# Layer norms of a fused macaron block: two of four token tiles scaled by ScalarE with a bias formed by GpSimd, the other two by VectorE

## Chip, core and metric

One core of one Trainium2 chip runs one kernel launch. The metric is the device time of that core in microseconds (us), as the median of the runs. Engines are named as in the profile: PE (TensorE matmuls), PEld (its weight loads), DVE (VectorE), ACT (ScalarE), POOL (GpSimd), SP (SyncE, which here only issues DMAs). All arithmetic of the kernel is fp32.

## What is computed

The input is x of shape 8 x 1024 x 256: 8 batches of 1024 tokens. Six residual steps follow one another, and each begins with a layer norm without gain or offset over the 256 features of a token:

```python
def _layernorm(x, axis=-1, eps=1e-05):
    m = jnp.mean(x, axis=axis, keepdims=True)
    v = jnp.var(x, axis=axis, keepdims=True)
    return (x - m) / jnp.sqrt(v + eps)

x = x + 0.5 * _L0_ffn_ref(_layernorm(x), ...)    # token-shifted gated feed-forward
x = x + _L0_attn_ref(_layernorm(x), ...)         # chunked linear attention, 16 heads of 16
x = x + 0.5 * _L0_ffn_ref(_layernorm(x), ...)
x = x + 0.5 * _L1_ffn_ref(_layernorm(x), ...)    # dense layer + routed low-rank experts
x = x + _L1_attn_ref(_layernorm(x), ...)         # causal softmax attention with rotary positions
x = x + 0.5 * _L1_ffn_ref(_layernorm(x), ...)
```

## The kernel before

Each batch is cut into two chunks of 512 tokens, and a chunk into four tiles of 128 tokens (a tile has its tokens on the 128 partitions and 256 features along them). Work is written as three kinds of streams that one function, weave, interleaves for every engine by the same list of ticks:

- the front of chunk c of batch b (streams q = 0 and 1): feed-forward, linear attention, feed-forward, expert layer, and the q, k, v projections, with five layer norms per chunk;
- the tail (streams q = 2 and 3): output projection of the softmax attention and the last expert layer, with one layer norm per chunk;
- the core: the softmax attention. At core tick u PE multiplies the transposed scores of unit u + 1 (tscore, L766, two matmuls into two banks), ACT takes the exponentials of unit u (L1311, two instructions), POOL cuts the causal diagonal (L1459), PE multiplies probabilities and values (values, L785), and PE and DVE also compute the row maxima of a later group (score L751, reduced on DVE by L1105 and L1108).

A batch's front overlaps the core of the batch before it and the tail of an earlier one. Every engine executes its instructions in the order in which weave writes them, so an instruction that waits for a semaphore holds up all that stands behind it on its engine. tscore's two score banks are used again by the next unit: PE may not start L766 of unit u + 2 before ACT has finished the exponential of unit u + 1 that reads the same bank (semaphore exp_done).

There are 5 x 2 x 8 + 2 x 8 = 96 layer norms. Each is spread over the engines like this, with tick numbers counted from the norm's first step:

- tick 0, DVE, ln_dve: four bn_stats (L820) and four bn_aggr (L823) leave mean and variance of the four tiles in mv;
- tick 1, POOL, ln_pool: variance plus epsilon (L1328), then to the power -0.5 into rstd (L1330), for all four tiles at once;
- tick 2, DVE: four tensor_scalar (L829), (x - mean) * rstd, one per tile, after a wait for rstd; each raises semaphore xn;
- tick 3, PE, ln_pe: after xn has counted four, eight transposes (L498) into two banks;
- tick 4, ACT, ln_act: two copies of these banks into SBUF (L1130), from which the layer's matmuls read.

On ACT nothing of the norm stands before tick 4; ln_act begins with four idle ticks. At each tick the core's exponentials come ahead of the streams' work on ACT.

## Time and profile before

| | us |
|---|---|
| median of 3 runs | 2897.83 |
| lowest and highest of these | 2895.37, 2906.7 |
| the profiled execution, whole | 2895.98 |
| its span in the trace | 2894.2 |

Busy shares of the span: PE 90%, PEld 60%, DVE 64%, ACT 43%, POOL 26%. Mean granted TensorE clock: 0.942 of full speed.

Busy shares tell how full an engine is, not whether the others wait for it. For that the profile has the waits (which engine was idle, until what ended it), and the timeline, which lists instructions in order of time with the idle time of the engine just before each in brackets. Times of places in the trace are counted from the start of the span.

### The profile page before, as it was taken

How to read it: one execution, taken by the hardware profiler on the slowest of the kernel's cores; microseconds unless marked ns; L12 is line 12 of the kernel's file. 1: busy time of each engine (PE TensorE's matmuls, PEld its weight loads, DVE VectorE, ACT ScalarE, POOL GpSimd, SP SyncE). 2: the span in 40 equal slices, each digit the busy share in tenths (PEclk: the TensorE clock that was granted, in tenths of full speed). 3: DMA queues.
4: the chain of work that ended last, by engine and by line, in shares of the span. 5: the costliest groups of instructions: out<-in, count | busy, mean ns of one | idle time of the engine just before them, and what ended most of it. 6: DMA issues, size and time to landing. Idle time of an engine off the chain costs nothing.

```text
span 2894.2 us, 45502 instructions
## 1 busy us (share of the span) xinstructions
PE 2596.9 (90%) x15278; PEld 1724.5 (60%) x15278; DVE 1851.5 (64%) x5534; ACT 1230.1 (43%) x2802; POOL 749.9 (26%) x1283
## 2 busy tenths in 40 slices
PE   4884899989999999999999999999999999988886
PEld 3562566556666666566665666566665666655544
DVE  5543667766677567766676665775677666766642
ACT  1321244444444444444444444444444444444452
POOL 2321232223222332223322232222322233221111
PEclk8996799989999999999999999999999999999998
DMA  2014012411233112422044113331134221443211
GB/s 61 1 44 128 13 41 61 136 37 34 59 105 100 40 42 69 128 57 58 19 114 129 34 34 63 101 100 40 42 77 124 53 57 29 106 113 81 64 38 48
DMA packets 137423, 193.97 MB, mean 67 GB/s; under 512 B 49439, under 2 KB 111214, under 8 KB 127854
## 3 DMA queue, kind: packets, MB, share of 16 engines
q1 hardware_dynamic: 131808, 190.89, 26.2%
q8 instruction: 129, 2.11, 0.3%
q10 hardware_dynamic: 5390, 0.18, 0.1%
q14 instruction: 96, 0.79, 0.1%
HBM read 122.34 MB, written 67.63 MB: 66 GB/s over the span
## 4 chain that ended last, share of the span: by engine, by line
PE 70%; DVE 20%; DMA 4%; issue 2%; POOL 1%; ACT 1%; SPq 1%; DVEq 0%; ACTq 0%; POOLq 0%
PE bank L785 8%; PE bank L766 8%; PE bank L751 7%; PE bank L588 5%; DVE bank L1105 4%; PE bank L679 4%; PE bank L568 4%; PE bank L528 4%; PE bank L537 4%; PE bank L693 4%; PE bank L519 3%; PE bank L498 2%; PE bank L623 2%; DVE stats L820 2%; PE bank L634 2%
## 5 line engine op out<-in xcount | busy, mean ns | idle before, releaser
L1311 ACT ACTIVATE pexp<-bank 128x512 f32<-128x512 f32 (+3 forms) x1536 | 677.0, 498 | 581.8 <-PE bank L766 581.5
L1105 DVE CUSTOM_DVE_ANT_0 bank<-bank,maskneg 128x256 f32<-128x256 f32 (+3 forms) x1024 | 484.6, 510 | 288.5 <-PE bank L751 286.1
L751 PE MATMUL bank<-stk,stq 128*128 128x512 f32 (+3 forms) x1536 | 503.1, 393 | 107.0 <-DVE mxa L1105 36.8
L766 PE MATMUL bank<-stq,stk 128*128 128x512 f32 (+3 forms) x1536 | 553.0, 432 | 33.1 <-ACT pexp L1311 28.2
L766 PEld LDWEIGHTS bank<-stq,stk 128*128 128x128 f32 x1536 | 270.9, 197 | 312.8 <-ACT pexp L1311 174.0
L1108 DVE TENSOR_REDUCE mxa<-bank 128x1 f32<-128x512 f32 x512 | 348.5, 685 | 143.6 <-PE bank L751 140.2
L1459 POOL TENSOR_SCALAR_AFFINE_SELECT pexp<-pexp 128x256 f32<-128x256 f32 x512 | 214.0, 425 | 749.4 <-ACT pexp L1311 749.4
L751 PEld LDWEIGHTS bank<-stk,stq 128*128 128x128 f32 x1536 | 282.3, 200 | 190.3 <-issue 126.7
L785 PE MATMUL bank<-pexp,vsm 128*32 128x512 f32 (+3 forms) x3072 | 347.9, 526 | 8.4 <-POOL pexp L1459 8.0
L1377 POOL TENSOR_SCALAR_AFFINE_SELECT arena<-arena 128x512 f32<-128x512 f32 x128 | 79.8, 647 | 393.0 <-ACT arena L1213 393.0
L588 PE MATMUL bank<-arena 32*128 32x256 f32 x1024 | 152.7, 417 | 9.4 <-DVE arena L912 6.1
L1328 POOL TENSOR_SCALAR varep<-mv 128x4 f32<-128x4 f32 x96 | 22.5, 234 | 468.9 <-DVE mv L823 468.9
L1130 ACT COPY xnT<-bank 128x512 f32<-128x512 f32 x160 | 88.3, 600 | 126.2 <-PE bank L498 125.9
L519 PE MATMUL bank<-arena,wk 128*128 128x256 f32 x512 | 137.5, 417 | 5.0 <-DVE arena L853 4.9
L498 PE MATMUL bank<-ident,arena 128*128 128x128 f32 x768 | 114.7, 298 | 30.3 <-DVE arena L829 29.3
L588 PEld LDWEIGHTS bank<-arena 32*128 32x128 f32 x1024 | 92.6, 193 | 65.8 <-issue 47.7
L785 PEld LDWEIGHTS bank<-pexp,vsm 128*32 128x32 f32 x3072 | 62.8, 110 | 112.8 <-issue 90.5
L498 PEld LDWEIGHTS bank<-ident,arena 128*128 128x128 f32 x768 | 98.1, 154 | 49.9 <-DVE arena L829 34.1
L519 PEld LDWEIGHTS bank<-arena,wk 128*128 128x128 f32 x512 | 105.8, 211 | 36.5 <-issue 12.3
L537 PE MATMUL bank<-wv,arena 128*128 128x256 f32 x512 | 122.5, 383 | 1.0
L528 PE MATMUL bank<-wr,arena 128*128 128x256 f32 x512 | 122.8, 383 | 0.1
L1433 POOL TENSOR_TENSOR arena<-arena 128x1024 f32<-128x1024 f32 x32 | 75.8, 2368 | 171.0 <-DVE arena L1027 171.0
(186 smaller groups left out, 4056.8 us busy)
## 6 DMA issues: line engine op xcount, KB each, us to landing
stq<-q_halves SPq DMA_DIRECT2D x128, 256.0 KB
arena<-rope_table SPq DMA_DIRECT2D x8, 2048.0 KB
q_halves<-arena SPq DMA_DIRECT2D x32, 512.0 KB, 2.8
k_halves<-arena SPq DMA_DIRECT2D x32, 512.0 KB, 2.8
stk<-k_halves SPq DMA_DIRECT2D x64, 256.0 KB
stk<-k_halves SPq DMA_DIRECT2D x128, 128.0 KB
v_rows<-arena SPq DMA_DIRECT2D x16, 544.0 KB, 4.1
vsm<-v_rows SPq DMA_DIRECT2D x16, 544.0 KB, 3.9
```

The source lines that it names most:

```text
L498: last = nc.tensor.transpose(bk[:, t * P:(t + 1) * P], src[:, t, k * P:(k + 1) * P], ident[:])
L519: last = mm(bk[:, m * D:(m + 1) * D], wk0[:, k, m * P:(m + 1) * P], xmA[:, h, k], start=k == 0, stop=k == KT - 1)
L528: last = mm(bk[:, i * D:(i + 1) * D], xmB[:, p, k, i * P:(i + 1) * P], wr0[:, k], start=k == 0, stop=k == KT - 1)
L537: last = mm(bk[:, i * D:(i + 1) * D], kact[:, p, k, i * P:(i + 1) * P], wv0[:, k], start=k == 0, stop=k == KT - 1)
L588: last = mm(bks[i][:, k * D:(k + 1) * D], khT[rows, k, j * P:(j + 1) * P], qbd[rows, j % 2, k], start=k == 0, stop=k == KT - 1, skip_group ...
L751: last = mm(bk[:, col:col + n], stq[b_][:, h % 2, qb * P:(qb + 1) * P], stk[b_][:, h % 2, k0:k0 + n], start=True, stop=True)
L766: mm(ps(j)[:, 0:n], stk[b_][:, j, kb * P:(kb + 1) * P], stq[b_][:, j, (c + 1) * CH - n:(c + 1) * CH], start=True, stop=True).then_inc(s["t ...
L785: last = mm(ps(2)[HP * j:HP * (j + 1), CH - n:CH], vsm[:, kb, at:at + HP], pexp[:, (u - 1 + j // 2) % NPX, j % 2, 0:n], start=kb == 0, sto ...
L1105: last = nc.vector.tensor_tensor_reduce(out=sc, in0=sc, in1=maskneg[:, CH - n:CH], scale=1.0, scalar=LOWEST, op0=ALU.add, op1=ALU.max, acc ...
L1108: last = nc.vector.reduce_max(dst, sc, AX)
L1311: nc.scalar.activation(pexp[:, u % NPX, j, 0:n], ps(j)[:, 0:n], ACT.Exp, scale=DK ** -0.5).then_inc(s["exp_done"], 1)
L1459: nc.gpsimd.affine_select(out=v, in_=v, compare_op=ALU.is_ge, fill=0.0, base=0, pattern=[[0, 2], [1, P]], channel_multiplier=-1).then_inc( ...
```

## The change

Two of the four scaling instructions of each norm move from DVE to ACT. ACT computes x times a per-partition scale plus a per-partition bias, so POOL now also forms the bias, minus mean times rstd, and writes it over the mean in mv: one instruction negates the four means (ahead of L1328's work), a last one multiplies by rstd. The semaphore rs counts three per norm. DVE's two remaining instructions use the same bias (multiply, then add). ln_act keeps two idle ticks, waits for rs, scales tiles 2 and 3, and idles for two ticks more. PE's and SP's instructions stay as they are.

```diff
-                    nc.vector.wait_ge(s["rs"][q], 2 * norms(q, b, n) + 2)
-                    for t in range(4):
-                        nc.vector.tensor_scalar(dst[:, t], xs[:, t], mv[:, q, t, 0:1], rstd[:, q, t:t + 1], ALU.subtract,
-                                                ALU.mult).then_inc(s["xn"][q], 1)
+                    nc.vector.wait_ge(s["rs"][q], 3 * norms(q, b, n) + 3)
+                    for t in range(2):
+                        nc.vector.tensor_scalar(dst[:, t], xs[:, t], rstd[:, q, t:t + 1], mv[:, q, t, 0:1], ALU.mult,
+                                                ALU.add).then_inc(s["xn"][q], 1)
...
-                def ln_act(q, b, n):
-                    yield from idle(4)
+                def ln_act(q, b, n, dst):
+                    yield from idle(2)
+                    nc.scalar.wait_ge(s["rs"][q], 3 * norms(q, b, n) + 3)
+                    for t in range(2, 4):
+                        nc.scalar.activation(dst[:, t], xq(q)[:, t], ACT.Identity, bias=mv[:, q, t, 0:1],
+                                             scale=rstd[:, q, t:t + 1]).then_inc(s["xn"][q], 1)
+                    yield from idle(2)
...
                     nc.gpsimd.wait_ge(s["ln"][q], 8 * norms(q, b, n) + 8)
+                    nc.gpsimd.tensor_scalar(mv[:, q, :, 0], mv[:, q, :, 0], -1.0, None, ALU.mult)
                     nc.gpsimd.tensor_scalar(varep[:, q], mv[:, q, :, 1], EPS, None, ALU.add).then_inc(s["rs"][q], 1)
-                    nc.gpsimd.wait_ge(s["rs"][q], 2 * norms(q, b, n) + 1)
+                    nc.gpsimd.wait_ge(s["rs"][q], 3 * norms(q, b, n) + 1)
                     nc.gpsimd.tensor_tensor(rstd[:, q], varep[:, q], mhalf[:], ALU.pow).then_inc(s["rs"][q], 1)
+                    nc.gpsimd.wait_ge(s["rs"][q], 3 * norms(q, b, n) + 2)
+                    nc.gpsimd.tensor_tensor(mv[:, q, :, 0], mv[:, q, :, 0], rstd[:, q], ALU.mult).then_inc(s["rs"][q], 1)
```

ACT around the third norm of chunk 1 (the trace's place near 1448 us), before: pexp is the exponentials' output, bank0 the score banks, wide a small tile of the expert router.

```order
L1311 ACTIVATE pexp<-bank0 128x512 [waits t_ps,pv_done]
L1311 ACTIVATE pexp<-bank0 128x512 [waits t_ps]
L1311 ACTIVATE pexp<-bank0 128x512 [waits t_ps,pv_done]
L1311 ACTIVATE pexp<-bank0 128x512 [waits t_ps]
L1242 ACTIVATE wide<-wide 128x16 [waits es0]
L1311 ACTIVATE pexp<-bank0 128x384 [waits t_ps,pv_done]
```

The same place after the change (the exponentials are L1316 there, the router's step L1247):

```order
L1316 ACTIVATE pexp<-bank0 128x512 [waits t_ps,pv_done]
L1316 ACTIVATE pexp<-bank0 128x512 [waits t_ps]
L1130 ACTIVATE arena<-x,mv,rstd 128x256 [waits rs1]
L1130 ACTIVATE arena<-x,mv,rstd 128x256
L1316 ACTIVATE pexp<-bank0 128x512 [waits t_ps,pv_done]
L1316 ACTIVATE pexp<-bank0 128x512 [waits t_ps]
L1247 ACTIVATE wide<-wide 128x16 [waits es0]
```

The two scalings, with their wait for rs, stand between two pairs of exponentials that followed one another before.

ACT around the fifth norm of chunk 1 (near 1530 us), before; ypv is the copy of the attention's sums out of PSUM:

```order
L1311 ACTIVATE pexp<-bank0 128x384 [waits t_ps,pv_done]
L1311 ACTIVATE pexp<-bank0 128x384 [waits t_ps]
L1317 COPY ypv<-bank1 128x512 [waits r_full,pv_done]
L1311 ACTIVATE pexp<-bank0 128x384 [waits t_ps,pv_done]
L1311 ACTIVATE pexp<-bank0 128x384 [waits t_ps]
```

and after:

```order
L1316 ACTIVATE pexp<-bank0 128x384 [waits t_ps,pv_done]
L1316 ACTIVATE pexp<-bank0 128x384 [waits t_ps]
L1322 COPY ypv<-bank1 128x512 [waits r_full,pv_done]
L1130 ACTIVATE arena<-x,mv,rstd 128x256 [waits rs1]
L1130 ACTIVATE arena<-x,mv,rstd 128x256
L1316 ACTIVATE pexp<-bank0 128x384 [waits t_ps,pv_done]
L1316 ACTIVATE pexp<-bank0 128x384 [waits t_ps]
```

Here too the pair stands directly ahead of the next unit's exponentials.

POOL at the third norm of chunk 1, before:

```order
L1414 TENSOR_SCALAR narrow<-narrow 128x4 [waits es0]
L1416 TENSOR_TENSOR narrow<-narrow,mhalf 128x4 [waits ep0]
L1328 TENSOR_SCALAR varep<-mv 128x4 [waits ln1]
L1330 TENSOR_TENSOR rstd<-varep,mhalf 128x4 [waits rs1]
L1459 AFFINE_SELECT pexp<-pexp 128x2x128 [waits exp_done] x4
```

and after:

```order
L1422 TENSOR_SCALAR narrow<-narrow 128x4 [waits es0]
L1424 TENSOR_TENSOR narrow<-narrow,mhalf 128x4 [waits ep0]
L1333 TENSOR_SCALAR mv<-mv 128x4 [waits ln1]
L1334 TENSOR_SCALAR varep<-mv 128x4
L1336 TENSOR_TENSOR rstd<-varep,mhalf 128x4 [waits rs1]
L1338 TENSOR_TENSOR mv<-mv,rstd 128x4 [waits rs1]
L1467 AFFINE_SELECT pexp<-pexp 128x2x128 [waits exp_done] x4
```

The causal selects of the core stand behind four small instructions instead of two.

## Rows read from the trace of the kernel before

**Rows 1.** The page's busy shares, and its line of granted clock (tenths) in 40 slices.

```profile
PE 2596.9 (90%) x15278; PEld 1724.5 (60%) x15278; DVE 1851.5 (64%) x5534; ACT 1230.1 (43%) x2802; POOL 749.9 (26%) x1283
...
PEclk8996799989999999999999999999999999999998
```

**Rows 2.** Waits of PE, whole span: waiting line, releaser: us, times, longest.

```profile
PE bank L751 <- DVE mxa L1105: 36.8, 34, 2.2
...
PE bank L498 <- DVE arena L829: 29.3, 8, 6.8
PE bank L766 <- ACT pexp L1311: 28.2, 43, 1.5
```

**Rows 3.** Groups by line: form and count | busy us, mean ns | idle before, releaser.

```profile
L829 DVE TENSOR_SCALAR arena<-x,mv,rstd 128x256 f32<-128x256 f32 x320 | 112.8, 414 | 10.3 <-POOL rstd L1330 9.2
...
L1144 ACT ACTIVATE arena<-xnT,mu 128x512 f32<-128x512 f32 x64 | 43.8, 752 | 0.1
L1157 ACT ACTIVATE arena<-arena 128x512 f32<-128x512 f32 x64 | 40.0, 632 | 0.0
...
L1238 ACT ACTIVATE arena<-arena 128x256 f32<-128x256 f32 x32 | 13.5, 422 | 45.0 <-DVE arena L972 45.0
...
L1330 POOL TENSOR_TENSOR rstd<-varep,mhalf 128x4 f32<-128x4 f32 x96 | 100.1, 1043 | 8.0
...
L1328 POOL TENSOR_SCALAR varep<-mv 128x4 f32<-128x4 f32 x96 | 22.5, 234 | 468.9 <-DVE mv L823 468.9
```

**Rows 4.** Timeline, third norm of chunk 1: start, us, engine, line, what [idle before].

```profile
1448.37 1.08 ACT L1311 ACTIVATE pexp<-bank 128x512 f32<-128x512 f32 x2 [0.16 <-PE bank L766]
...
1449.36 1.04 POOL L1330 TENSOR_TENSOR rstd<-varep,mhalf 128x4 f32<-128x4 f32 x1
...
1451.50 1.01 PE L766 MATMUL bank<-stq,stk 128*128 128x384 f32 x2
...
1453.26 0.77 PE L751 MATMUL bank<-stk,stq 128*128 128x256 f32 x2 [0.32 <-DVE mxa L1105]
```

**Rows 5.** Timeline, fifth norm of chunk 1.

```profile
1529.42 0.91 ACT L1311 ACTIVATE pexp<-bank 128x384 f32<-128x384 f32 x2
...
1530.66 0.23 POOL L1328 TENSOR_SCALAR varep<-mv 128x4 f32<-128x4 f32 x1 [4.73 <-DVE mv L823]
1530.97 1.04 POOL L1330 TENSOR_TENSOR rstd<-varep,mhalf 128x4 f32<-128x4 f32 x1
...
1531.37 0.47 PE L751 MATMUL bank<-stk,stq 128*128 128x512 f32 x1 [1.80 <-DVE mxa L1105]
...
1532.97 0.80 PE L766 MATMUL bank<-stq,stk 128*128 128x256 f32 x2
```

**Rows 6.** Timeline, second norm of the next batch's chunk 0.

```profile
1615.76 1.04 POOL L1330 TENSOR_TENSOR rstd<-varep,mhalf 128x4 f32<-128x4 f32 x1
...
1617.10 1.09 ACT L1311 ACTIVATE pexp<-bank 128x512 f32<-128x512 f32 x2 [1.02 <-PE bank L766]
...
1617.97 0.77 PE L766 MATMUL bank<-stq,stk 128*128 128x512 f32 x2
...
1619.96 0.47 PE L751 MATMUL bank<-stk,stq 128*128 128x512 f32 x1 [1.23 <-DVE mxa L1105]
```

**Rows 7.** Timeline, fourth norm of chunk 1.

```profile
1486.42 1.09 ACT L1311 ACTIVATE pexp<-bank 128x512 f32<-128x512 f32 x2 [0.58 <-PE bank L766]
...
1486.96 1.05 POOL L1330 TENSOR_TENSOR rstd<-varep,mhalf 128x4 f32<-128x4 f32 x1
...
1490.34 1.03 PE L766 MATMUL bank<-stq,stk 128*128 128x512 f32 x2
```

**Rows 8.** Timeline, tail norm of chunk 0, and a norm of the first batch.

```profile
1596.35 0.47 PE L751 MATMUL bank<-stk,stq 128*128 128x512 f32 x1 [0.52 <-DVE mxa L1105]
...
183.84 1.38 DVE L829 TENSOR_SCALAR arena<-x,mv,rstd 128x256 f32<-128x256 f32 x4 [1.11 <-POOL rstd L1330]
185.27 1.97 PE L498 MATMUL bank<-ident,arena 128*128 128x128 f32 x8 [5.80 <-DVE arena L829]
```

**Rows 9.** Stretches: PE, PEld, DVE, ACT, POOL busy (instructions), granted clock, DMA share, GB/s.

```profile
1532.50:1535.90 3.40, 3.40 (x16) 2.73 (x13) 2.79 (x10) 0.94 (x3) 0.66 (x2) 0.50 0.00 0
```

More of the change, by code:

```diff
@@ L1133, in ffn_act @@
                 def ffn_act(c, b, f):
-                    yield from ln_act(c, b, 2 * f)
+                    yield from ln_act(c, b, 2 * f, xns)
                     xT_ready(nc.scalar, c, b, 2 * f)
@@ L1177, in lin_act @@
                 def lin_act(c, b):
-                    yield from ln_act(c, b, 1)
+                    yield from ln_act(c, b, 1, xns)
                     yield
@@ L1234, in exp_act @@
                     e = 1 if q == 3 else 0
-                    yield from ln_act(q, b, n)
+                    yield from ln_act(q, b, n, xns if q < NC else xnsG[q - NC])
                     yield from idle(2)
@@ L1252, in qkv_act @@
                 def qkv_act(c, b):
-                    yield from ln_act(c, b, 4)
+                    yield from ln_act(c, b, 4, xnsq)
                     yield from idle(3)
```

## The prediction, made before the changed kernel ran

> **What bounds the kernel now.** The reading order was: busy shares, granted clock, waits of PE, and then the timeline at each place where a norm passes ACT. PE is busy for 90% of the span, DVE for 64%, ACT for 43%, and the clock is near full in all but the first slices [rows 1]. So PE bounds the kernel, and a change to DVE or ACT counts only through the moments at which PE waits. These are few: the largest sum, against DVE's reductions, is 36.8 us, for the scaled tiles of a norm PE waits 29.3 us in 8 places, and for exponentials 28.2 us in 43 places [rows 2]. The last is small because ACT normally starts an exponential as soon as its scores are there and has it done before PE comes back for the bank. In the timeline the reader should look at that reserve: how long before PE's next L766 the exponential was done.
>
> **Part 1: what DVE gains.** Four L829 instructions take 1.38 us together when they follow one another [rows 8], two take about 0.7, so DVE gets 0.66 us back per norm, 63 us over 96 norms. Nearly all of it falls beside PE's work. It reaches PE only where PE waits for a DVE run that contains an L829. I went through PE's waits for such runs ([rows 4, 6, 8] are examples) and counted 38 of them; at 0.66 us or the length of the wait, whichever is less, they come to 19 us, and that is the upper end of the gain. Much of it can't be had: where L829 itself starts with rstd's arrival, as it does for 9.2 us in all [rows 3], it now also waits for the bias. What stays in a batch is the wait of 0.52 us behind the tail's norm [rows 8], which should vanish (5 batches, 2.6 us), and 0.32 us behind the third norm of chunk 1 [rows 4], which part 3 already nets.
>
> **Part 2: what the bias costs.** POOL executes the negation and the product, each on 128x4. L1328 is such an instruction, at 234 ns [rows 3]. A semaphore step costs 0.08 us more (L1328 starts 0.31 us before L1330, of which 0.23 is its own [rows 5]). So rstd comes 0.2 us later and the bias 0.3 us after it: 0.5 us, and about 0.1 us until the waiting engine starts. I take 0.65 us from the old end of L1330 to the start of the scaling. The lower bound is 0.35 us (the negation hidden, the product at half L1328's time), the upper 0.9 us (both near twice as long); it can't fall below nothing, since both instructions stand in the chain to the bias. POOL's 45 us more of busy time are covered by its 26% share, except that the causal selects behind a norm come 0.5 us later; where PE waits for these it also waits for ACT in part 3, so I cost them at nothing.
>
> **Part 3: what ACT's pair costs.** No row has an ACTIVATE with two per-partition operands. The nearest is L1238, same shape, from SBUF, at 422 ns; L1144 has one such operand and takes 752 ns for 512 columns, where L1157, without one, takes 632 [rows 3]. So an operand is worth up to 0.12 us, and one scaling 0.62 to 0.66 us. Neighbours overlap by about 0.1 us, which gives 1.15 us for the pair. The ends are 0.8 us (two L1238) and 1.4 us (two L1144).
>
> Weighed against the notes: the Trainium skill, page "ScalarE: Activation LUTs", section "What ACT_TABLE_LOAD costs", says that each per-partition pointer operand adds about 93 ns to an ACTIVATE and that neighbours overlap by as much. By its figures a scaling would be an estimate of 585 ns and the pair 1.08 us; the sum below would be about 2 us smaller. L1144 against L1157 speaks for a slightly higher price.
>
> More than its length, the place of the pair matters. ACT's pair waits for POOL, and behind it stands the next unit's exponential. It ends 0.65 + 1.15 = 1.8 us after the old end of L1330. I compared that with the reserve at all twelve norms of a batch; the pattern recurs from batch to batch.
>
> - Third norm of chunk 1 [rows 4]: L1330 ended at 1450.40, the pair ends at 1452.2. The exponentials began at 1448.37 and wait behind it, 3.8 us late. The first takes 0.54 us, so L766 starts at 1452.84 instead of 1451.50: 1.34 us. The wait of 0.32 us further on disappears in it. Net 1.0 us, seven batches: 7 us.
> - Fifth norm of chunk 1 [rows 5]: L1330 ended at 1532.01, the pair ends at 1533.8, the first exponential at 1534.3, and L766 starts 1.4 us later than at 1532.97. PE has no wait just behind it that could take this up. Seven batches: 10 us.
> - Second norm of chunk 0 [rows 6]: L1330 ended at 1616.80, the pair at 1618.6, then the router's small exponential and the first of the pair, so L766 is 1.5 us late. But PE waited 1.23 us for DVE right behind it, so 0.3 us stays: 1.5 us for five batches, and about 1 us once at the corresponding norm of the third batch.
> - Fourth norm of chunk 1 [rows 7]: L1330 ended at 1488.01, the exponential finishes near 1490.4, just when L766 starts at 1490.34: 0.1 us, seven batches, 1 us.
> - The other eight: rstd is there before ACT arrives, or ACT idles for longer than the pair takes, or PE returns over 2 us later. Nothing.
> - First batch and the end, where PE waits for the scaled tiles themselves (8 places, [rows 2, 8]): before, the tiles were ready 0.1 (the semaphore) + 1.38 = 1.5 us after L1330; now ACT's two are the last, at 1.8 us. That is 0.3 us in each of 8 places: 2.4 us.
>
> **The sum.** 7 + 10 + 2.5 + 1 + 2.4 = 22.9 us of loss, less 2.6 us of gain: 20 us. Two things are left out of it and I set them against each other. Some of PE's lateness will be taken up by later waits for DVE or DMA, about a quarter by eye, 5 us. And the clock: it was at 0.50, that is 1.2 GHz, for a stretch of 3.4 us right after the 1.80 us wait of the fifth norm [rows 5, 9], although PE was busy throughout. Where PE idles longer, more such stretches should follow. Four more in the run at half their length are 7 us. From the profiled execution, 2895.98 us, the sum gives 2916; the median of the runs lies 1.9 us above that, so 2918 us.
>
> **Rivals.**
>
> A. The delay is absorbed. All that is late on PE meets waits that would have been there anyway, and three quarters vanish: +5 us, 2903 us. For it: PE waits 66 us for DVE in the two largest sums alone [rows 2]. Against it: at the two dearest places PE runs on without a wait behind L766.
>
> B. DVE's relief wins: the exponentials arrive in time because POOL and ACT are quicker than I assume, and nearly all the 19 us of part 1 come through less the 2.4 us at the tiles: 2881 us. It decides from the point at which the pair ends before PE's reserve is used up, 0.45 us after L1330 in the third norm (1.8 less 1.34). The pair alone takes 0.8 us at the least, so this is unlikely.
>
> C. The clock: every one of the 14 dear places brings one more stretch at half clock, at 1.7 us each: 24 us in place of the forecast's 7, 2935 us. For it: the one drop behind a 1.8 us wait, after which PE would now idle for 3.2 us in all. The Trainium skill, page "TensorE: Matmul & The Clock Gate", Part 1, says that the clock is granted by how busy PE has been recently; by that rule this rival is what would happen, and the trace agrees as far as the drop behind the wait goes. Against it: where the clock is low already, as in [rows 9], it can't fall twice.
>
> **How the numbers follow.** Forecast, 2918 us, chance 0.52; its own range is 2906 to 2930 (pair and bias at their bounds move 14 places by 0.65 us each way, 9 us, and the tiles' 8 places by 0.5 us each). A: 0.22. B: 0.06. C: 0.17. The rest is for what I don't see. A measurement of this kernel tells about 0.5% from no change, 14.5 us. Slower by more than that begins at 2912: most of the forecast (0.42), C (0.17) and a little of the rest, 0.60. Within: the low part of the forecast (0.10), A and a little of the rest, 0.33. Faster: B and a little, 0.07. The range runs from 2896 to 2944.
>
> **What would show it right or wrong.** In the changed kernel's profile the waits of L766 for L1311's successor should grow from 28 to over 45 us, with single waits near 3 us behind the third and fifth norm of chunk 1. A new ACT group of 192 scalings should show 0.6 us each and idle time before it put down to POOL. DVE's busy time should fall by about 63 us, POOL's rise by 40 to 50. The mean granted clock should be the same or up to 0.01 lower. The prediction is wrong if L766's waits stay near 28 us (then the reserve was larger than read), or if they grow and the time doesn't (then A), or if DVE's waits, rows L1105 and L1108, fall by more than 10 us (then B).

## The result, and the profile after

The changed kernel takes 2922.7 us (median, 2920.9 to 2934.68); in the same comparison the kernel before takes 2896.6 us (2894.98 to 2906.7). The ratio is 1.0094, 95% interval 1.0074 to 1.0114: slower, by 26 us. The measured time lies 5 us above the forecast of 2918 us and inside its range of 2896 to 2944, and the sign is right. The working behind the number holds less well, as the runs below show: two of its terms were far too small, and they cancel.

In the profiled execution of the changed kernel (2921.8 us) the span is 25.9 us longer and the granted clock lower: span and clock of before, then of after.

```profile
core 0: 2894.2 us, clock 0.942
```

```profile
core 0: 2920.1 us, clock 0.928
```

The page's busy shares and its clock line, which answer to [rows 1]:

```profile
PE 2623.6 (90%) x15278; PEld 1748.5 (60%) x15278; DVE 1793.0 (61%) x5342; ACT 1323.8 (45%) x2994; POOL 793.6 (27%) x1475
...
PEclk8897899989999999999999999999999999999997
```

DVE's busy time falls by 58.5 us, ACT's rises by 93.7 and POOL's by 43.7. PE has the same 15278 matmuls, but is busy for 26.7 us longer. So it is idle for 296.5 us, against 297.4 before. **PE waits no longer than it did; its work takes longer.** That is the first thing to read here, and it is not what a sum of late starts would show.

The waits of PE (waiting line, releaser: us in total, times, longest), against [rows 2]:

```profile
PE bank L766 <- ACT pexp L1316: 47.0, 62, 2.3
...
PE bank L498 <- ACT arena L1130: 28.7, 6, 7.0
...
PE bank L751 <- DVE mxa L1105: 22.5, 16, 2.1
...
PE bank L785 <- POOL pexp L1467: 12.5, 16, 1.3
```

The wait for exponentials grows by 18.8 us and that for POOL's selects by 4.5 (it was 8.0 before, also in 16 places). The wait for DVE's row maxima mxa, the largest before, falls by 14.3. The scaled tiles keep PE waiting as long as before, now for ACT.

The groups that answer to [rows 3] (line, engine, form, count | busy us, mean ns | idle before, releaser):

```profile
L1336 POOL TENSOR_TENSOR rstd<-varep,mhalf 128x4 f32<-128x4 f32 x96 | 100.2, 1044 | 8.0
L1130 ACT ACTIVATE arena<-x,mv,rstd 128x256 f32<-128x256 f32 x160 | 87.8, 600 | 178.6 <-POOL mv L1338 178.6
L829 DVE TENSOR_SCALAR arena<-x,rstd,mv 128x256 f32<-128x256 f32 x160 | 60.6, 421 | 26.3 <-POOL mv L1338 25.5
L1333 POOL TENSOR_SCALAR mv<-mv 128x4 f32<-128x4 f32 x96 | 23.0, 240 | 452.4 <-DVE mv L823 451.7
...
L1338 POOL TENSOR_TENSOR mv<-mv,rstd 128x4 f32<-128x4 f32 x96 | 19.4, 202 | 7.5
```

The rows with x160 hold 160 of the 192 scalings of each engine; the other 32 read another tile. A scaling on ACT takes 600 ns, and a pair 1.09 us in the timeline, where 1.15 was forecast. By the Trainium skill ("ScalarE: Activation LUTs", "What ACT_TABLE_LOAD costs") the estimate was 1.08 us; the trace agrees. The negation takes 0.24 us and the product 0.20.

The timeline at the third norm of chunk 1 in the changed kernel (start, us, engine, line, what, idle before), against [rows 4]:

```profile
1462.91 1.04 POOL L1336 TENSOR_TENSOR rstd<-varep,mhalf 128x4 f32<-128x4 f32 x1
...
1464.03 0.20 POOL L1338 TENSOR_TENSOR mv<-mv,rstd 128x4 f32<-128x4 f32 x1
...
1464.27 1.09 ACT L1130 ACTIVATE arena<-x,mv,rstd 128x256 f32<-128x256 f32 x2 [2.80 <-POOL mv L1338]
...
1465.27 1.06 ACT L1316 ACTIVATE pexp<-bank 128x512 f32<-128x512 f32 x2
...
1465.89 1.17 PE L766 MATMUL bank<-stq,stk 128*128 128x384 f32 x2 [0.51 <-ACT pexp L1316]
```

ACT stands still for 2.80 us, with the exponentials queued behind it, and PE's scores start 1.94 us after the end of rstd. Before it was 1.10 us. At the fifth norm, against [rows 5]:

```profile
1544.97 1.04 POOL L1336 TENSOR_TENSOR rstd<-varep,mhalf 128x4 f32<-128x4 f32 x1
1545.04 0.19 PEld L751 LDWEIGHTS bank<-stk,stq 128*128 128x128 f32 x1 [2.02 <-issue]
1545.07 0.47 PE L751 MATMUL bank<-stk,stq 128*128 128x512 f32 x1 [1.79 <-DVE mxa L1105]
...
1545.46 1.85 PE L785 MATMUL bank<-pexp,vsm 128*32 128x512 f32 x8
...
1546.33 1.09 ACT L1130 ACTIVATE arena<-x,mv,rstd 128x256 f32<-128x256 f32 x2 [3.08 <-POOL mv L1338]
...
1547.33 0.84 ACT L1316 ACTIVATE pexp<-bank 128x384 f32<-128x384 f32 x2
1547.85 0.66 PEld L766 LDWEIGHTS bank<-stq,stk 128*128 128x128 f32 x2 [2.23 <-ACT pexp L1316]
1547.85 0.96 PE L766 MATMUL bank<-stq,stk 128*128 128x256 f32 x2 [0.54 <-ACT pexp L1316]
```

The same: 1.84 us after rstd instead of 0.96. The places and the order of events are those of the prediction. What it didn't show is the clock. The stretch that begins here, beside [rows 9] (busy us of PE, PEld, DVE, ACT and POOL with instructions, granted clock, DMA share, GB/s):

```profile
1545.62:1552.44 6.82, 6.28 (x27) 4.30 (x20) 2.87 (x11) 3.71 (x8) 1.76 (x5) 0.50 0.01 1
```

6.8 us at 0.50, which is 1.2 GHz. [rows 9] has 3.4 us. Over the seven batches from the second on, the time at half clock within 14 us of this norm is 10.2 us before and 47.6 us after; behind the third norm it is 47.6 us in both; behind the second norm of chunk 0, 30.6 and 53.6. In the whole span it is 337.9 us before and 423.3 after, 85.4 more.

**What a microsecond at half clock costs.** PE was busy for 2333.6 us at full and 263.3 at half clock before, 2291.2 and 332.4 after, with the same work. So 69.1 us at half clock did what 42.4 us did at full clock, and the difference is the 26.7 us. The second way to this price uses all runs of all kernels, since each run lists its mean clock, and the runs of one kernel scatter a little in time and in clock. Over 183 runs in 17 groups (a kernel on one chip), each against its group's mean, time falls by 1.93 us (standard error 0.07, correlation -0.90) for each 0.001 of clock. Such a step is 5.8 us at half clock, so 0.33 us for each of them, near the 26.7 / 85.4 = 0.31 from the trace. Both are observed together and not forced, so a late start can stand behind a part of either. The two experiments with a fill, below, change the half-clock time at one place on purpose.

With this price I split each difference of means into what goes with the clock (its change times 1.93 us per 0.001) and the rest, which is waiting and work. For the changed kernel it is 0.942 in the profile of before against 0.9268 as the mean of four runs, 29 us, where the times differ by 26: all of it, as far as the clock of one execution of before can tell.

| kernel | ratio, 95% interval | us against before | clock | with the clock | rest | PE idle |
|---|---|---|---|---|---|---|
| e1_wait_only | 1.0013 (0.9998, 1.0029) | +4.6 | 0.9399 to 0.9387 | +2.3 | +2.3 | +0.9 |
| e3_bias_only | 1.0057 (1.0039, 1.0075) | +17.1 | 0.9399 to 0.9349 | +9.6 | +7.5 | +6.6 |
| e4_dve_two_tiles | 0.9910 (0.9882, 0.9939) | -23.5 | 0.9399 to 0.9457 | -11.3 | -12.2 | -10.9 |
| e2_pair_twice | 1.0210 (1.0184, 1.0236) | +62.2 | 0.9399 to 0.9335 | +12.3 | +49.9 | +51.0 |
| e7_fifth | 1.0051 (1.0032, 1.0071) | +15.5 | 0.9374 to 0.9343 | +6.1 | +9.4 | +10.4 |
| e6_third_fifth | 1.0076 (1.0051, 1.0101) | +22.5 | 0.9374 to 0.9323 | +10.0 | +12.5 | +13.3 |
| e8_not_third_fifth | 1.0007 (0.9989, 1.0026) | +1.5 | 0.9374 to 0.9337 | +7.2 | -5.7 | -4.8 |
| e5_six_ready_norms | 0.9949 (0.9930, 0.9967) | -14.7 | 0.9374 to 0.9427 | -10.2 | -4.5 | -6.0 |
| e9_fifth_filled | 1.0033 (1.0017, 1.0049) | +11.1 | 0.9376 to 0.9379 | -0.5 | +11.6 | -1.6 |
| e11_fill_alone | 0.9999 (0.9984, 1.0014) | +1.0 | 0.9376 to 0.9413 | -7.0 | +8.0 | -1.6 |
| e10_second_of_0 | 1.0003 (0.9991, 1.0016) | +1.5 | 0.9376 to 0.9373 | +0.6 | +0.9 | +2.6 |
| e12_fourth_norms | 1.0004 (0.9991, 1.0017) | +1.4 | 0.9388 to 0.9387 | 0.0 | +1.4 | -1.1 |

"us against before" are means of runs beside means of the kernel before on the same chip; like the intervals, they are good to 4 to 8 us. Names are those of the sections below. The last column is PE's idle time in the one profiled execution, against the 297.4 us of before. It is read from the trace and not from the runs' clock, and it agrees with the rest to 2.5 us in every row, once the 11.2 us of added matmuls are counted in e9_fifth_filled and e11_fill_alone. So the split into clock and rest stands on two readings.

### The profile page after: what moved, and what is told of

It reads as the page before. It is cut to its first block, busy times and chain, and to the rows that moved or that the text cites. A ratio compares the mean times of both kernels' runs of the same rounds, so it can differ in the third digit from the quotient of the medians.

```text
span 2920.1 us, 45694 instructions
## 1 busy us (share of the span) xinstructions
PE 2623.6 (90%) x15278; PEld 1748.5 (60%) x15278; DVE 1793.0 (61%) x5342; ACT 1323.8 (45%) x2994; POOL 793.6 (27%) x1475
## 4 chain that ended last, share of the span: by engine, by line
PE 69%; DVE 11%; DMA 3%; issue 2%; POOL 2%; ACT 2%; SPq 1%; DVEq 0%; ACTq 0%
PE bank L766 9%; PE bank L785 8%; PE bank L751 8%; PE bank L588 4%; PE bank L679 4%; PE bank L519 4%; PE bank L528 3%; PE bank L537 3%; PE bank L693 3%; PE bank L568 3%; PE bank L498 3%; DVE bank L1105 3%; PE bank L623 2%; PE bank L736 2%; PE bank L680 2%
## 5 line engine op out<-in xcount | busy, mean ns | idle before, releaser
L1316 ACT ACTIVATE pexp<-bank 128x512 f32<-128x512 f32 (+3 forms) x1536 | 675.6, 496 | 499.4 <-PE bank L766 499.1
L1105 DVE CUSTOM_DVE_ANT_0 bank<-bank,maskneg 128x256 f32<-128x256 f32 (+3 forms) x1024 | 485.2, 511 | 338.4 <-PE bank L751 336.5
L766 PE MATMUL bank<-stq,stk 128*128 128x512 f32 (+3 forms) x1536 | 563.2, 439 | 50.4 <-ACT pexp L1316 47.0
L751 PE MATMUL bank<-stk,stq 128*128 128x512 f32 (+3 forms) x1536 | 504.4, 396 | 90.7 <-DMA stk<-k_halves 32.0
L766 PEld LDWEIGHTS bank<-stq,stk 128*128 128x128 f32 x1536 | 276.4, 200 | 341.7 <-ACT pexp L1316 223.4
L751 PEld LDWEIGHTS bank<-stk,stq 128*128 128x128 f32 x1536 | 287.1, 203 | 165.5 <-issue 101.8
L785 PE MATMUL bank<-pexp,vsm 128*32 128x512 f32 (+3 forms) x3072 | 350.5, 530 | 13.2 <-POOL pexp L1467 12.5
L1130 ACT ACTIVATE arena<-x,mv,rstd 128x256 f32<-128x256 f32 x160 | 87.8, 600 | 178.6 <-POOL mv L1338 178.6
L498 PE MATMUL bank<-ident,arena 128*128 128x128 f32 x768 | 124.8, 316 | 29.0 <-ACT arena L1130 28.7
L1333 POOL TENSOR_SCALAR mv<-mv 128x4 f32<-128x4 f32 x96 | 23.0, 240 | 452.4 <-DVE mv L823 451.7
L498 PEld LDWEIGHTS bank<-ident,arena 128*128 128x128 f32 x768 | 107.9, 165 | 48.8 <-ACT arena L1130 30.8
```

Source lines behind the costliest of these rows:

```text
L498: last = nc.tensor.transpose(bk[:, t * P:(t + 1) * P], src[:, t, k * P:(k + 1) * P], ident[:])
L751: last = mm(bk[:, col:col + n], stq[b_][:, h % 2, qb * P:(qb + 1) * P], stk[b_][:, h % 2, k0:k0 + n], start=True, stop=True)
L766: mm(ps(j)[:, 0:n], stk[b_][:, j, kb * P:(kb + 1) * P], stq[b_][:, j, (c + 1) * CH - n:(c + 1) * CH], start=True, stop=True).then_inc(s["t ...
L785: last = mm(ps(2)[HP * j:HP * (j + 1), CH - n:CH], vsm[:, kb, at:at + HP], pexp[:, (u - 1 + j // 2) % NPX, j % 2, 0:n], start=kb == 0, sto ...
L1105: last = nc.vector.tensor_tensor_reduce(out=sc, in0=sc, in1=maskneg[:, CH - n:CH], scale=1.0, scalar=LOWEST, op0=ALU.add, op1=ALU.max, acc ...
L1316: nc.scalar.activation(pexp[:, u % NPX, j, 0:n], ps(j)[:, 0:n], ACT.Exp, scale=DK ** -0.5).then_inc(s["exp_done"], 1)
```

## The experiments

### The parts of the change, one at a time

The theory was that of the prediction: the pair's place ahead of exponentials makes the loss. First the wait without the work, in the kernel before:

```diff
                 def ln_act(q, b, n):
-                    yield from idle(4)
+                    yield from idle(2)
+                    nc.scalar.wait_ge(s["rs"][q], 2 * norms(q, b, n) + 2)
+                    yield from idle(2)
...
```

> The kernel before, with ScalarE's wait for rstd at the place where the changed kernel has it, and nothing else: no scaling on ScalarE, no bias. Theory 1 (ScalarE's order: the loss comes from the next unit's exponential ending after PE wants the bank): the wait ends 0.1 us after L1330, 1.7 us earlier than the pair does in the changed kernel. At the third norm of chunk 1 the first exponential would then end 0.4 us before L766, at the fifth 0.4 us before it. So no change: 2894 to 2901 us. Rival (any wait of ScalarE for GpSimd in front of the exponentials costs as much as it lasts): 14 places of 2 to 2.5 us, 2925 us or more.

Measured: 2904.67 us beside 2902.36, ratio 1.0013. That ACT stops for rstd ahead of the exponentials costs 4 us by the ratio and at most 8 by its interval, far from the 25 us or more of the rival. The reserve of PE's next L766 covers it, as the prediction read from [rows 4, 5].

Then the bias chain alone, with DVE scaling all four tiles by it (multiply, then add, after a wait for the bias, as in the changed kernel). The two lines that it adds on POOL:

```diff
...
+                    nc.gpsimd.tensor_scalar(mv[:, q, :, 0], mv[:, q, :, 0], -1.0, None, ALU.mult)
                     nc.gpsimd.tensor_scalar(varep[:, q], mv[:, q, :, 1], EPS, None, ALU.add).then_inc(s["rs"][q], 1)
...
+                    nc.gpsimd.tensor_tensor(mv[:, q, :, 0], mv[:, q, :, 0], rstd[:, q], ALU.mult).then_inc(s["rs"][q], 1)
```

> The changed kernel with all four tiles scaled by VectorE from GpSimd's bias, and ScalarE as before the change. It shows what the bias chain on GpSimd costs. Theory 1: the scaling starts 0.5 to 0.6 us later where it waited for rstd: 0.2 us at the third norm and 0.5 us at the second of chunk 0 per batch, and 0.5 us at 8 places of the first batch and the end, together 5 to 10 us: 2902 to 2907 us. Rival (the bias chain is the loss): 2915 us or more.

Measured: 2919.09 us, ratio 1.0057, 17 us over before: a miss, and where the rival was. Half of the loss goes with the clock. Its waits of PE, after the line of before for POOL's selects:

```profile
PE bank L785 <- POOL pexp L1459: 8.0, 16, 0.7
```

```profile
PE bank L751 <- DVE mxa L1105: 36.5, 28, 2.9
PE bank L498 <- DVE arena L829: 33.9, 13, 7.4
...
PE bank L785 <- POOL pexp L1462: 12.5, 16, 1.3
```

The tiles of DVE, which now waits for the bias, keep PE waiting 4.6 us longer than in [rows 2]. The causal selects, which stand behind the chain on POOL, keep it 4.5 us longer, though no pair stands on ACT here. The waits for mxa don't grow. The prediction had costed the bias only as a part of ACT's lateness; it let DVE's own delay and the selects go free.

Then DVE's relief alone. This kernel leaves tiles 2 and 3 out of the computation: DVE scales tiles 0 and 1, and PE transposes these twice.

```diff
-                            last = nc.tensor.transpose(bk[:, t * P:(t + 1) * P], src[:, t, k * P:(k + 1) * P], ident[:])
+                            last = nc.tensor.transpose(bk[:, t * P:(t + 1) * P], src[:, t % 2, k * P:(k + 1) * P], ident[:])
...
-                    for t in range(4):
+                    for t in range(2):
                         nc.vector.tensor_scalar(dst[:, t], xs[:, t], mv[:, q, t, 0:1], rstd[:, q, t:t + 1], ALU.subtract,
-                                                ALU.mult).then_inc(s["xn"][q], 1)
+                                                ALU.mult).then_inc(s["xn"][q], 2)
```

> The kernel before with only tiles 0 and 1 of each norm scaled by VectorE, and PE transposing these two tiles twice, so tiles 2 and 3 are left out of the computation (the output isn't the reference's); no bias and nothing on ScalarE. It shows what VectorE's relief alone is worth. Theory 1: 0.52 us at the tail's norm (5 places), 0.3 and 0.66 us at the third norm of chunk 1 and second of chunk 0, 0.66 us where PE waits for the tiles (8 places): 15 us faster, 2878 to 2886 us; 19 us at most. Rival (VectorE's time is beside PE's everywhere): 2896 us.

Measured: 2878.41 us beside 2902.36, ratio 0.9910, 24 to 26 us faster, where 15 and at most 19 were expected. Its waits of PE, beside [rows 2]:

```profile
PE bank L766 <- ACT pexp L1311: 27.8, 40, 1.5
PE bank L751 <- DVE mxa L1105: 27.4, 28, 2.0
PE bank L498 <- DVE arena L829: 24.7, 7, 6.2
```

9.4 us less at the row maxima mxa, 4.6 less at the tiles, 0.4 less for exponentials; PE's idle time as a whole is 10.9 us less. The direct gain is 12 us in the table, inside the prediction's upper end of 19 and far above the 2.6 us that it took. The other 11 us go with the clock: 0.9457, the highest of all kernels here.

Last, the pair executed twice in the changed kernel:

```diff
...
                     for t in range(2, 4):
+                        nc.scalar.activation(dst[:, t], xq(q)[:, t], ACT.Identity, bias=mv[:, q, t, 0:1],
+                                             scale=rstd[:, q, t:t + 1]).then_inc(s["bs"][q], 1)
+                    nc.scalar.wait_ge(s["bs"][q], 2 * norms(q, b, n) + 2)
+                    for t in range(2, 4):
...
```

> The changed kernel with ScalarE's pair of scalings executed twice at each norm, the second pair behind a wait for the first, so 1.2 us more of ScalarE per norm and nothing else. Theory 1: at the third and fifth norm of chunk 1 PE's L766 comes 1.2 us later still (14 places, 17 us), the fourth norm of chunk 1, which had just no reserve, joins them (7 places, 8 us), the second of chunk 0 takes 5 us, and the places where PE waits for the scaled tiles 8 us: 38 us more than the changed kernel, 2955 to 2970 us with what the clock adds. Rival (the loss is GpSimd's bias chain and not ScalarE): nothing but the 8 us at the tiles, 2931 us.

Measured: 2963.06 us, ratio 1.0210, in the theory's range: 34 us over the changed kernel for 1.13 us more in each norm.

```profile
PE bank L766 <- ACT pexp L1320: 76.9, 70, 3.4
PE bank L498 <- ACT arena L1134: 36.1, 7, 8.2
```

The wait for exponentials grows by 29.9 us and that for tiles by 7.4: here the loss is open waiting, PE idles for 348.4 us. So the lateness mechanism is real, and what comes on top of the changed kernel's lateness shows as idle time of PE.

### Which norms carry the loss

In these kernels only chosen norms are split, the rest stay as before. The bias has a tile and a semaphore of its own (bs), so that norms that aren't split keep their mean. It is also formed behind rstd, and DVE waits for rstd alone. So these kernels don't have the delay on DVE's side that e3_bias_only prices, and split at all twelve norms they would not be the changed kernel; that version was not run. Among themselves they differ in one line:

```diff
...
+                def on_act(q, n):
+                    return (q, n) == (1, 4)
...
-                    for t in range(2):
+                    for t in range(2 if on_act(q, n) else 4):
...
+                    if on_act(q, n):
+                        nc.scalar.wait_ge(s["bs"][q], 2 * biases(q, b, n) + 2)
...
```

q is the stream (0 and 1 the chunks of the front, 2 and 3 the tail), n counts norms from 0.

> Only the fifth norm of chunk 1 (one norm of twelve in a batch) is split between the engines as in the changed kernel; all others are as before. The bias stands in a tile of its own and is formed behind rstd, so VectorE waits for rstd alone. Theory 1 with the clock: L766 comes about 1.2 us later in seven batches (8 us), and the half-clock stretches behind these seven places grow from 10 us in sum to nearly 48 us, as in the changed kernel (they were 10.2 and 47.6 there); at 0.3 to 0.4 us per us that is 12 us more: 18 to 22 us slower than the kernel before. Rival (the lateness alone, and the clock of the changed kernel comes from elsewhere): 6 to 8 us slower. Rival (absorbed later): 0 to 3 us.

Measured: 2920.47 us beside 2905.69, 14.8 us slower: between theory and rival. One norm of twelve carries over half of the whole loss. The time at half clock behind it is 47.6 us, as in the changed kernel: 6.8 us at each of the seven places, where before three of the seven have 3.4 us and four have none. At 0.31 us each these 37 us would be 12; the table, from the mean clock of the runs, has 6.1 (standard error 2). That difference is not explained.

```diff
-                    return (q, n) == (1, 4)
+                    return (q, n) in ((1, 2), (1, 4))
```

> The third and the fifth norm of chunk 1 are split, all others as before. Theory 1 with the clock: as the run with the fifth alone, and at the third norm 1.1 us more in seven places less 0.3 us of VectorE's wait: 6 us on top; its stretches at half clock are 6.8 us each already and don't grow. 24 to 28 us slower than the kernel before, as much as the whole change. Rival (the loss is spread over all norms): 2 of 12 norms, 5 us.

Measured: 2927.32 us, 21.6 us slower, just below the theory.

```diff
-                    return (q, n) == (1, 4)
+                    return (q, n) not in ((1, 2), (1, 4))
```

> All norms are split except the third and fifth of chunk 1, which stay as before. Theory 1: what is left is VectorE's relief against the second norm of chunk 0 and the tiles of the first batch: between 8 us faster and 4 us slower than the kernel before. Rival (the loss is spread over all norms): 10 of 12 norms, 20 us slower.

Measured: 2906.46 us, ratio 1.0007: no difference. Two norms of twelve are the loss, the other ten cost nothing net; 22.5 and 1.5 us in the table add up to 24, near the 26 of the changed kernel. By the table even that is a balance, +7.2 with the clock and -5.7 of waiting.

```diff
-                    return (q, n) == (1, 4)
+                    return (q, n) in ((0, 0), (0, 2), (0, 4), (1, 0), (1, 1), (2, 0))
```

> Split are only the six norms of a batch at which, in the changed kernel's trace, ScalarE's pair had its bias waiting and no wait of its own (first, third and fifth of chunk 0, first and second of chunk 1, the tail's of chunk 0); the other six stay as before. Theory 1: no exponential is late, and VectorE's 0.66 us reach PE at the tail's norm (0.5 us in 5 places, with a stretch at half clock less now and then): 3 to 8 us faster than the kernel before. Rival (ScalarE's pair delays PE at any norm by its own length): 6 norms in 7 batches, 20 us slower or more.

Measured: 2891.01 us (2886.97 to 2894.12) beside 2905.69, ratio 0.9949, interval 0.9930 to 0.9967: 14.7 us faster, more than the theory's 3 to 8, and not the way of the rival. **This version beats both kernels**, narrowly by the half per cent and clearly by its interval. It splits the norms at which rstd is there when ACT arrives, or at which PE's reserve is long. Its waits of PE:

```profile
PE bank L758 <- DVE mxa L1112: 32.9, 29, 2.1
...
PE bank L773 <- ACT pexp L1324: 28.5, 44, 1.5
```

The wait for exponentials is that of before (28.2), that for row maxima 3.9 us less.

Between this version and the one with ten norms lie four norms and 16 us. Two runs asked which norm it is.

```diff
-                    return (q, n) == (1, 4)
+                    return (q, n) == (0, 1)
```

> Only the second norm of chunk 0 is split between DVE and ACT, eleven of twelve norms stay as before. Nothing is left out of the computation. It asks which of the places outside the third and fifth norm of chunk 1 costs the 15 us that lie between the run with ten norms split (2 us over before) and the one with six (15 us under). Theory: this norm, by the clock: the half-clock time behind it grows from 31 us to 45 us or more, and the time by 5 to 10 us, ratio 1.002 to 1.0035. Rival: the lateness of the scores behind this norm lands on the wait for DVE that follows it, so the time is within 2 us of before or shorter, and the half-clock time stays near 31 to 37 us; then the 15 us come from the fourth norms.

Measured: 2907.68 us beside 2904.99, ratio 1.0003. The half-clock time behind the norm grows from 30.6 us to 37.2. PE's waits for exponentials grow from 28.2 to 37.2 us and those for mxa fall from 36.8 to 29.5. The rival holds: the lateness lands on a wait that was there.

```diff
-                    return (q, n) == (1, 4)
+                    return (q, n) in ((0, 3), (1, 3))
```

> Only the fourth norms of chunk 0 and of chunk 1 are split between DVE and ACT, ten of twelve norms stay as before. Nothing is left out of the computation. These are the last places between the run with ten norms split (2 us over before) and the one with six (15 us under) apart from the second norm of chunk 0 (0.8 us over when split alone) and one norm of the tail. Theory, that the places add up: the fourth norms carry the rest, 8 to 13 us over before, ratio 1.003 to 1.0045, with the half-clock time of the run up by 15 us or more. Rival, that they don't add up (a place costs nothing alone, and the loss comes from several late norms in one batch, or is the relief of DVE given back): within 4 us of before, ratio 0.9985 to 1.0015.

Measured: 2901.61 us beside 2901.02, ratio 1.0004. The theory that places add up falls here: the second norm of chunk 0 costs 1 us and the two fourth norms together 1 us, each within 5 us to a side. (The one profiled execution of e12_fourth_norms has 374.2 us at half clock, 36 more than that of before, which is the theory's mark. But it is one of the three slowest of its twelve runs, and the mean clock of all of them is that of before, 0.9387 against 0.9388.) The last of the four, the tail's in chunk 1, was not split alone. In the table the 16 us are all in the column of the clock (-10.2 against +7.2), and none in the rest (-4.5 against -5.7). What brings the clock down in the one and up in the other stays **open**. That last norm and several late norms in one batch are the candidates left; neither was tested.

### Is it the clock or the late start?

At the fifth norm PE idles 1.8 us for DVE and then, in the split kernel, 1.0 to 1.4 us more for the exponentials (0.6 once). The next kernel is e7_fifth with work put into that second wait:

```diff
                 def ln_pe(q, b, n, src):
-                    yield from idle(3)
+                    yield from idle(2)
+                    early = None
+                    if (q, n) == (1, 4) and b:
+                        early = f_take(q, b, "xT", n, 0)
+                        for i in range(6):
+                            mm(early[:, 0:P], ident[:], ident[:], start=True, stop=True)
+                    yield
```

> Only the fifth norm of chunk 1 is split between DVE and ACT, as in the run e7_fifth, and in batches two to eight PE executes six more 128x128 matmuls (0.8 us together at full clock, into the bank that the norm's transposes then overwrite) between the values' matmuls and the scores that come late there. They fill part of the wait that the late exponential leaves. Nothing is left out of the computation. In e7_fifth the half-clock time behind this norm rose from 10 us to 48 us in seven batches, and the time by 14.8 us. Theory, that most of this is the clock, which falls because PE has idled: the half-clock time there goes back towards 10 us, and of the 14.8 us only the lateness itself stays, 6 to 9 us over before, ratio 1.002 to 1.003. Rival, that the lateness itself is the loss and the half clock follows from something else: the half-clock time there stays near 48 us, and the time is that of e7_fifth or longer by what of the fill the wait does not cover, 15 to 20 us over before, ratio 1.005 to 1.007.

The same fill in the kernel before:

> The kernel before with the six 128x128 matmuls alone, at the fifth norm of chunk 1 in batches two to eight; no norm is scaled by ACT. This prices the fill where PE does not wait for an exponential. Nothing is left out of the computation. If the fill lies on PE's path and changes nothing else, it costs seven times 0.8 us: 5 to 6 us over before, ratio 1.002. If it also takes away stretches at half clock that the kernel before has there (10 us in all), it is 2 us less. The rival, that the wait for DVE behind the norm (1.8 us) absorbs it: no difference, with the wait shorter by 0.8 us.

Timeline of PE at the fifth norm, first of e7_fifth, then with the fill (in the latter the fill is the line of ident alone):

```profile
1537.11 0.47 PE L758 MATMUL bank<-stk,stq 128*128 128x512 f32 x1 [1.80 <-DVE mxa L1112]
1537.51 1.51 PE L792 MATMUL bank<-pexp,vsm 128*32 128x512 f32 x8
1540.00 0.96 PE L773 MATMUL bank<-stq,stk 128*128 128x256 f32 x2 [0.98 <-ACT pexp L1324]
```

```profile
1546.33 0.47 PE L764 MATMUL bank<-stk,stq 128*128 128x512 f32 x1 [1.80 <-DVE mxa L1118]
1546.72 1.07 PE L798 MATMUL bank<-pexp,vsm 128*32 128x512 f32 x8
1547.72 1.60 PE L498 MATMUL bank<-ident 128*128 128x128 f32 x12
1549.21 0.76 PE L779 MATMUL bank<-stq,stk 128*128 128x256 f32 x2
```

The scores (128x256, L773 and L779) start 2.89 and 2.88 us after the score group's first matmul: equally late. (So it is at four of the seven places. At the other three the clock is at half during the values or the fill, and the scores start another 1.0 to 1.5 us later.) The six matmuls of the fill run as twelve instructions and take 1.60 us at full clock, twice what both expectations had. The stretches behind, of e7_fifth and then of the filled kernel, in the columns of [rows 9]:

```profile
1538.00:1544.82 6.82, 5.84 (x28) 4.52 (x20) 2.73 (x10) 3.75 (x9) 1.57 (x5) 0.50 0.00 0
```

```profile
1547.20:1554.00 6.80, 6.80 (x50) 4.50 (x43) 3.75 (x11) 4.28 (x10) 1.98 (x6) 1.00 0.06 13
```

With the wait filled the clock stays at 1.00, that is 2.4 GHz. The values' eight matmuls take 1.07 us instead of 1.51, and the half-clock time behind the seven norms is 10.2 us again instead of 47.6.

The place shown needs care: in e7_fifth the clock falls at 1538.00, 1.0 us before the wait for exponentials begins, so that wait can't have made it fall there. All seven places tell more. In the kernel before, with the 1.8 us wait alone, the clock falls behind three of them, and for 3.4 us. With the second wait it falls behind all seven, and for 6.8 us. With the second wait filled it is three and 3.4 us again. What the second wait adds, and the fill takes away, is the second half of each stretch and the stretches at the other four places. The time is 2916.94 us, ratio 1.0033, just above the theory's 1.002 to 1.003, which had counted on half the fill. PE executes 11.2 us more than in e7_fifth (7 x 1.60), and the kernel is not longer but, by the middle of the intervals, 5 us shorter. These intervals overlap, so the time alone doesn't decide; the clock of all runs does (0.9379, where e7_fifth has 0.9343; their kernels before have 0.9376 and 0.9374). In the table the 6 us with the clock are gone, and what stays is the rest, 11.6 us: the late start costs the more, the clock the lesser part at this norm.

In the kernel before the same fill goes into a place where no exponential is late (PE at its fifth norm):

```profile
1530.08 0.47 PE L757 MATMUL bank<-stk,stq 128*128 128x512 f32 x1 [1.79 <-DVE mxa L1111]
1530.48 1.06 PE L791 MATMUL bank<-pexp,vsm 128*32 128x512 f32 x8
1531.48 1.60 PE L498 MATMUL bank<-ident 128*128 128x128 f32 x12
1532.84 0.48 PE L772 MATMUL bank<-stq,stk 128*128 128x256 f32 x2
```

The scores start 1.16 us later than in [rows 5], counted from L751, 11.2 us of matmuls are added, and the time is 2906.02 beside 2904.99 us, ratio 0.9999 (0.9984 to 1.0014). Both the 5 to 6 us and their being absorbed by the DVE wait (1.79 us, as before) were wrong about the way: the clock rises from 0.9376 to 0.9413 and pays for it, 7.0 against 8.0 us in the table. In the profiled execution the half-clock time is 309.3 us against 337.9. Only 6.8 of these 28.6 us lie behind the seven norms themselves (3.4 us are left there of 10.2); why the clock is higher elsewhere too is open, and this execution, at 0.947, has a higher clock than the mean of its runs, 0.9413.

So idle time of PE at the fifth norm causes half clock behind it; this is forced here, not only observed. For the other places of the changed kernel it is inferred. The Trainium skill ("TensorE: Matmul & The Clock Gate", Part 1) says that the clock follows how busy PE has been recently; the runs agree. What the fill doesn't explain is all of the loss in e9_fifth_filled, 10 us over e11_fill_alone. Of these, 3.6 are in the table's rest. At the place shown the scores start only 0.12 us later, but summed over the seven places it is 3.2 us, which accounts for that part. The other 6.5 go with the clock. In the one profiled execution of each, the half-clock time differs by 49 us, about 30 of them in the third batch; part of the 49 is the high clock of the one execution of e11_fill_alone, and for the rest I have no cause.

## Why the prediction was right, and where it was not

**The place.** Right. ACT's pair stands ahead of exponentials at the third and fifth norm of chunk 1, and split alone these two cost 22 us where all twelve cost 26 (e6_third_fifth), the other ten nothing net (e8_not_third_fifth), with the bias formed as said there. Single waits of L766 near 3 us did not appear, the longest is 2.3; the total of 47.0 is over the 45 that was named.

**The sizes of the steps.** Right, and mostly a little high. Bias: the negation shifts rstd by 0.3 us and the scaling starts 0.32 us after it, 0.6 where 0.65 was taken. Pair: 1.09 for 1.15. L766 then comes 0.8 and 0.9 us later after rstd, with the 0.3 in front of it 1.1 to 1.2 us, where 1.34 and 1.4 were forecast. The fifth norm alone costs 9.4 us besides the clock (10 forecast), third and fifth together 12.5 (17 forecast). The fourth norms: 1.4 us (1 forecast). The second of chunk 0: 0.9 (2.5 forecast).

**Part 1, DVE's relief.** The first step that failed. It was taken at 2.6 us, from a single wait that was sure to vanish. Alone it brings 24 us, 12 of them without the clock. In the changed kernel the waits for L1105's mxa fall by 14.3 us. That is the prediction's own mark for rival B, and B's mechanism was indeed at work: the upper end of 19 us was the better reading of the rows than the value chosen. "PE's waits for a DVE run that contains an L829" should have been counted as gained until a row showed who is late next.

**Part 2, the bias on DVE's side.** Costed at nothing outside ACT's chain; alone it is 17 us, 7.5 without the clock. The causal selects behind it were set at nothing with the reason that PE waits for ACT there anyway; PE waits 4.5 us longer for them also where ACT has no pair (e3_bias_only). In the changed kernel the relief covers this cost.

**The clock.** The second step that failed. Four more stretches, 7 us, were taken and set against 5 us of absorption; it is 85 us more at half clock, and PE's busy time is 26.7 us longer. Rival C had the mechanism: at the fifth norm the half-clock time grows by 37 us in seven batches, 5.3 a place, at 0.31 us each 1.7 us a place, which is C's price (the runs' mean clock gives half of that, as said at e7_fifth). The reason given against C holds for the third norm alone, where the clock was low already (47.6 us in both). Of the rest of the growth 23 us lie behind the second norm of chunk 0 and 25 us elsewhere; C had looked at neither.

**The sum.** Waiting was forecast at +20, less 5 for what later waits take up, and came out at nothing (PE idles 0.9 us less); the clock was forecast at +7 and came out at +27. The total of 22 us was close to the measured 26 because relief and clock, both too small, have opposite signs. That is luck. (The prediction calls the 5 and the 7 left out of its sum. In its last step it adds 20 us to 2895.98 and then 1.9 for the median, which comes to the same 2918.) The parts run alone say so too: the bias chain +17 us, the relief -23.5, so that by subtraction some 32 us are left for the pair with its wait, if parts add; the forecast had 22.9 for pair and bias together and -2.6 for the relief. Had only the relief been read rightly (12 us in place of 2.6), the forecast would have been 2909 us, inside the 14.5 us that it called no change. Of the marks that the prediction named for itself, those for the groups came out (600 ns a scaling, POOL up by 43.7 us, DVE down by 58.5 where 63 was said), and those for the clock (0.014 lower, where up to 0.01 was said) and for DVE's waits did not: by its own list the fall of DVE's waits meant that the prediction was wrong.

## What to carry to other kernels

Where PE is 90% busy and its granted clock isn't at full, split a difference into PE's idle time and PE's busy time at half clock before telling a story of waits; here the idle time didn't change, since relief and lateness cancelled in it, and the whole loss showed in the second. Moving work to an emptier engine is worth doing place by place: an in-order engine that waits ahead of what PE needs next gives back the gain, so split only the norms whose inputs are ready (six of twelve: 0.9949), not ten of them (1.0007) or all (1.0094, where the bias also stands in DVE's way). And count the relief of the engine from which work is taken with the same care as the delay on the one that gets it, since both also move the clock.

## What the hardware showed that I had not expected

- 11.2 us of useless matmuls, put behind a 1.8 us wait at seven places, cost nothing measurable (0.9999, 0.9984 to 1.0014), while the mean clock rose from 0.9376 to 0.9413.
- A microsecond at half clock costs 0.31 to 0.33 us of time in this kernel, where PE is busy for 81% of the added half-clock time (69.1 of 85.4 us) and its work at half clock goes at 0.61 of the full rate (42.4 / 69.1), not at 0.50. In time that is 1.93 us for each 0.001 of mean clock, between runs of one and the same kernel.
- The kernel with the pair executed twice has more idle time of PE (348.4 us against 296.5) and yet a higher clock than the changed kernel (0.9335 as the mean of its runs, against 0.927; 0.936 against 0.928 in the profiled executions). More idle time in the sum doesn't mean more half clock. Where it falls must matter, but by which rule is open.
- Six fp32 matmuls of 128x128 by 128x128 ran as twelve instructions in 1.60 us, one each 133 ns, where the eight transposes of the same shape are eight instructions and take 1.03 us at full clock.
